# Values' matmuls in blocks of two key tiles, projection turns at units 3 and 11, score banks dealt by turns with work

**Profile.** The page is one execution under the profiler, slowest core; times in us unless marked ns, Lnnn a source line. Parts: engine busy times, 40 slices in busy tenths (PEclk is TensorE's granted clock), DMA queues, the critical chain, the costliest instruction groups (busy, mean ns, idle before and its releaser), DMA issues.

```text
span 754.0 us, 12441 instructions
## 1 busy us (share of the span) xinstructions
PE 686.3 (91%) x4501; PEld 170.7 (23%) x4501; DVE 658.6 (87%) x824; ACT 600.1 (80%) x1144; POOL 194.1 (26%) x350
## 2 busy tenths in 40 slices
PE   8989999999999999999899999999899988998751
PEld 4322212222222221222122221222111221122220
DVE  5388999999999999999999999999999999994367
ACT  4477888888888888888888888888888888889710
POOL 2400210320001416350241416441330013511413
PEclk9559999999999999999999999999999999999855
DMA  2740003342051103342062002342061000000401
GB/s 68 190 102 2 16 16 99 99 99 58 16 113 53 41 2 100 100 99 57 16 161 58 17 17 85 99 99 58 16 144 47 16 15 12 7 16 16 119 21 28
DMA packets 39513, 45.13 MB, mean 60 GB/s; under 512 B 7951, under 2 KB 22422, under 8 KB 39453
## 3 DMA queue, kind: packets, MB, share of 16 engines
q1 hardware_dynamic: 38444, 44.02, 22.1%
q10 hardware_dynamic: 1008, 0.33, 0.2%
HBM read 21.60 MB, written 22.74 MB: 59 GB/s over the span
## 4 chain that ended last, share of the span: by engine, by line
PE 51%; DVE 40%; issue 3%; ACT 3%; DMA 2%; POOL 0%; POOLq 0%; SPq 0%; DVEq 0%
DVE neg_max L992 34%; PE psum L592 19%; PE psum L539 17%; PE psum L576 5%; ACT probs L945 2%; PE psum L609 1%; DVE stats L1038 1%; PE psum L628 1%; DMA denom<-head_outputs 1%; DVE denom L1011 1%; PE psum L648 1%; PE psum L720 1%; PE psum L688 1%; PE psum L721 1%; PE psum L656 1%
## 5 line engine op out<-in xcount | busy, mean ns | idle before, releaser
L992 DVE TENSOR_REDUCE neg_max<-psum 128x1 f32<-128x1024 f32 x488 | 577.6, 1216 | 40.0 <-PE psum L539 35.6
L945 ACT ACTIVATE probs<-psum 128x512 f32<-128x512 f32 x1024 | 536.3, 602 | 91.7 <-PE psum L576 91.4
L576 PE MATMUL psum<-q_stack,k_stack 53*128 53x512 bf16 x1024 | 333.3, 387 | 9.9 <-ACT probs L945 5.8
L539 PE MATMUL psum<-k_stack,q_stack 51*128 51x512 bf16 x976 | 289.8, 384 | 29.3 <-DVE neg_max L992 15.9
L592 PE MATMUL psum<-probs,v_stage 128*32 128x512 f32 x2048 | 275.7, 612 | 0.0
L539 PEld LDWEIGHTS psum<-k_stack,q_stack 51*128 51x128 bf16 x976 | 58.5, 94 | 334.2 <-DVE neg_max L992 250.4
L1319 POOL TENSOR_TENSOR shift_parts<-neg_max,zeros 128x16 bf16<-128x16 f32 x32 | 7.0, 220 | 395.7 <-DVE neg_max L992 379.0
L576 PEld LDWEIGHTS psum<-q_stack,k_stack 53*128 53x128 bf16 x1024 | 72.6, 93 | 104.0 <-ACT probs L945 95.6
L592 PEld LDWEIGHTS psum<-probs,v_stage 128*32 128x32 f32 x2048 | 40.8, 108 | 70.8 <-issue 60.4
L1346 POOL TENSOR_TENSOR v_stage<-v_full,bias_all 128x32 f32<-128x32 f32 x128 | 27.1, 251 | 5.8 <-DVE k_parts L1202 5.8
L885 ACT ACTIVATE heads_sb<-psum 128x512 f32<-128x512 f32 x32 | 19.1, 597 | 6.0 <-PE psum L592 5.3
(11 more groups left out here) (133 smaller groups left out, 344.0 us busy)
## 6 DMA issues: line engine op xcount, KB each, us to landing
head_outputs<-heads_sb SPq DMA_DIRECT2D x32, 256.0 KB, 2.0
q_stack<-query_rows SPq DMA_DIRECT2D x30, 192.0 KB, 4.9
k_stack<-key_rows_scratch SPq DMA_DIRECT2D x30, 192.0 KB, 5.9
query_rows<-q_parts SPq DMA_DIRECT2D x18, 256.0 KB
key_rows_scratch<-k_parts SPq DMA_DIRECT2D x18, 256.0 KB
x_res<-in_x SPq DMA_DIRECT2D x4, 512.0 KB, 6.9
x_in<-in_x SPq DMA_DIRECT2D x3, 512.0 KB, 4.6
numer<-head_outputs SPq DMA_DIRECT2D x3, 512.0 KB, 4.7
```

The source lines that it names most:

```text
L539: mm = nc.tensor.matmul(max_slot(k)[:, kh, :], q_stack[rows, slot, head // 2, q0:q0 + 128], k_stack[rows, slot, head // 2, kh * 512:(kh + ...
L576: nc.tensor.matmul(ring(exp_turn(h, 2 * k + n)), k_stack[rows, slot, head // 2, kt * 128:(kt + 1) * 128], q_stack[rows, slot, head // 2, q ...
L945: nc.scalar.activation(probs[:, k, n, :], ring(exp_turn(h, 2 * k + n)), ACT.Exp)\
L992: nc.vector.tensor_reduce(neg_max[:, h % 2, column:column + 1], max_slot(k), op=ALU.max, axis=AX.XY, negate=True).then_inc(max_taken, 1)
```

**Starting point.**

| what | before |
|---|---|
| time, median of 3 runs | 755.75 us (754.79 to 756.57) |
| the profiled execution's own time | 755.82 us |
| its span | 754.0 us |
| TensorE matmul (PE) busy | 686.3 us (91%) |
| VectorE (DVE) busy | 658.6 us (87%) |
| ScalarE (ACT) busy | 600.1 us (80%) |
| GpSimd (POOL) busy | 194.1 us (26%) |
| chain that ended last | PE 51%, DVE 40%, issue 3%, ACT 3% |
| mean granted TensorE clock | 0.947 of full speed |

**Reference program.**

```python
q, k, v = proj(Wq, bq), proj(Wk, bk), proj(Wv, bv)      # (B=4, L=1024, H=16, hd=8)
scores = jnp.einsum('bqhd,bkhd->bhqk', q, k) / scale
scores = scores + bias[None, :, None, :]
attn = jax.nn.softmax(scores, axis=-1)
out = jnp.einsum('bhqk,bkhd->bqhd', attn, v).reshape(B, L, D)
x = layernorm(x + out @ Wo.T + bo)
...
x = layernorm(x + mxfp4_pseudo_quant(x, delta_act) @ mxfp4_pseudo_quant(weight, delta_w).T + bias)
```

**Modification.** It has four parts. The values' matmuls of two key tiles are issued together, behind every fourth unit (k = 1, 5, 9, 13), instead of one key tile behind every odd unit. The projection turns follow units 3 and 11 instead of 6 and 12. The three banks of the ring are dealt in the order of turns that have work, where before a projection turn without work still had a bank counted for it. And ScalarE copies the head sums behind unit 2 instead of unit 3.

```diff
-OWN_AT = (6, 12)
+OWN_AT = (3, 11)
 OWN_TURNS = len(OWN_AT)
 
 
-def exp_turn(h, e):
-
-    passed = sum(e >= 2 * (k + 1) for k in OWN_AT) if h < HALVES - 1 else 0
-    return h * (EXPS + OWN_TURNS) + e + passed
-
-
-def own_turn(h, n):
-
-    return h * (EXPS + OWN_TURNS) + 2 * (OWN_AT[n] + 1) + n
-
-
-EXP_TURNS = {exp_turn(h, e): (h, e) for h in range(HALVES) for e in range(EXPS)}
-OWN_TURN_AT = {own_turn(h, n): (h, n) for h in range(HALVES - 1) for n in range(OWN_TURNS)}
-ROW_TURNS = HALVES * EXPS + (HALVES - 1) * OWN_TURNS
-assert ROW_TURNS % 3 == 0 and len(EXP_TURNS) + len(OWN_TURN_AT) == ROW_TURNS
-
-
-def own_work(h, n, first, last):
-
+def own_work(b, h, n):
+
+    first, last = b == 0, b == B - 1
     return (not last, not last, not first, not last, not last, not first and n == 0, not first, False)[h]
 
 
-def occupant(turn, first, last):
-
-    p = turn - 3
-    while p >= 0 and p not in EXP_TURNS:
-        h, n = OWN_TURN_AT[p]
-        if own_work(h, n, first, last):
-            return p
-        p -= 3
-    return p if p >= 0 or not first else None
+def turns_in_order():
+
+    for b in range(B):
+        for h in range(HALVES):
+            for k in range(PAIRS):
+                yield b, h, "exp", 2 * k
+                yield b, h, "exp", 2 * k + 1
+                if k in OWN_AT and own_work(b, h, OWN_AT.index(k)):
+                    yield b, h, "own", OWN_AT.index(k)
+
+
+TURNS = list(turns_in_order())
+TURN_AT = {turn: n for n, turn in enumerate(TURNS)}
...
-            def wait_bank(b, turn, first, last):
-
+            def wait_bank(turn):
+
+                if TURN_AT[turn] < 3:
+                    pe.wait_ge(max_taken, LEAD)
+                    return
+                b, h, kind, n = TURNS[TURN_AT[turn] - 3]
                 nb, tb = b + 1, b - 1
-                p = occupant(turn, first, last)
-                if p is None:
-                    pe.wait_ge(max_taken, LEAD)
-                elif p < 0:
-                    pe.wait_ge(probs_ready, b * ROW_EXPS + p + 1)
-                elif p in EXP_TURNS:
-                    h, e = EXP_TURNS[p]
-                    pe.wait_ge(probs_ready, b * ROW_EXPS + h * EXPS + e + 1)
-                else:
-                    h, n = OWN_TURN_AT[p]
-                    if h == 0:
-                        pe.wait_ge(xT_copied, 2 * nb + n + 1)
-                    if h == 1:
-                        pe.wait_ge(q_copied, 2 * (nb - 1) + n + 1)
-                    if h == 2:
-                        pe.wait_ge(o_copied, 2 * tb + n + 1)
-                    if h == 3:
-                        pe.wait_ge(k_copied, 2 * (nb - 1) + n + 1)
-                    if h == 4:
-                        pe.wait_ge(v_copied, 2 * nb + n + 1)
-                    if h == 5:
-                        pe.wait_ge(xqT_copied, tb + 1)
-                    if h == 6:
-                        pe.wait_ge(f_copied, 2 * tb + n + 1)
-
-            def exp_half(h, k, n):
+                if kind == "exp":
...
-                            wait_bank(b, exp_turn(h, 2 * k + n), first, last)
-                            exp_half(h, k, n)
-                        if k == 1 or k == 3:
-                            if h > 0:
-                                weigh_values(b, h - 1, KT - 2 + k // 2)
-                            elif not first:
-                                weigh_values(tb, HALVES - 1, KT - 2 + k // 2)
-                        if k >= 5 and k % 2 == 1:
-                            weigh_values(b, h, (k - 5) // 2)
+                            wait_bank((b, h, "exp", 2 * k + n))
+                            exp_half(b, h, k, n)
+                        if k % HPS == 1:
+                            for kt in (0, 1):
+                                if k > HPS:
+                                    weigh_values(b, h, 2 * (k // HPS - 1) + kt)
+                                elif h > 0:
+                                    weigh_values(b, h - 1, KT - 2 + kt)
+                                elif not first:
+                                    weigh_values(tb, HALVES - 1, KT - 2 + kt)
                         if last and h == HALVES - 1 and k == 12:
 
                             pe.wait_ge(max_taken, TOTAL_HALVES * PAIRS)
                             project_out(FIRST, psum[:, 0, :], LAST_TILES[FIRST])
                         if k in OWN_AT:
                             n = OWN_AT.index(k)
-                            if own_work(h, n, first, last):
-                                turn = own_turn(h, n)
-                                dst, half = ring(turn), (n * KT // 2, (n + 1) * KT // 2)
-                                wait_bank(b, turn, first, last)
+                            if own_work(b, h, n):
+                                dst, half = ring(b, h, "own", n), (n * KT // 2, (n + 1) * KT // 2)
+                                wait_bank((b, h, "own", n))
...
-                        if k == 3 and h > 0:
+                        if k == 2 and h > 0:
                             copy_heads(b, h - 1)
-                        if k == 3 and h == 0 and not first:
+                        if k == 2 and h == 0 and not first:
                             copy_heads(tb, HALVES - 1)
```

More of the change, by code:

```diff
@@ L254, in lead_excess, with ring @@
             return probs[:, m % PAIRS, 0, :]
-        def ring(turn):
-            return psum[:, 4 + turn % 3, :]
+        def ring(b, h, kind, n):
+            return psum[:, 4 + TURN_AT[b, h, kind, n] % 3, :]
         qk_loaded, vo_loaded = sem("qk_loaded"), sem("vo_loaded")
@@ L572, in exp_half @@
-            def exp_half(h, k, n):
+            def wait_bank(turn):
[3 more added lines that the diff above has]
+                b, h, kind, n = TURNS[TURN_AT[turn] - 3]
+                nb, tb = b + 1, b - 1
+                if kind == "exp":
+                    pe.wait_ge(probs_ready, b * ROW_EXPS + h * EXPS + n + 1)
+                elif h == 0:
+                    pe.wait_ge(xT_copied, 2 * nb + n + 1)
+                elif h == 1:
+                    pe.wait_ge(q_copied, 2 * (nb - 1) + n + 1)
+                elif h == 2:
+                    pe.wait_ge(o_copied, 2 * tb + n + 1)
+                elif h == 3:
+                    pe.wait_ge(k_copied, 2 * (nb - 1) + n + 1)
+                elif h == 4:
+                    pe.wait_ge(v_copied, 2 * nb + n + 1)
+                elif h == 5:
+                    pe.wait_ge(xqT_copied, tb + 1)
+                elif h == 6:
+                    pe.wait_ge(f_copied, 2 * tb + n + 1)
@@ L574, in exp_half @@
+            def exp_half(b, h, k, n):
                 slot, qh, kt, head = h // 2, h % 2, 2 * (k // HPS) + n, k % HPS
                 rows = slice(head % 2 * TILE, head % 2 * TILE + EXP_K)
-                nc.tensor.matmul(ring(exp_turn(h, 2 * k + n)), k_stack[rows, slot, head // 2, kt * 128:(kt + 1) * 128],
+                nc.tensor.matmul(ring(b, h, "exp", 2 * k + n), k_stack[rows, slot, head // 2, kt * 128:(kt + 1) * 128],
                                  q_stack[rows, slot, head // 2, qh * HALF:(qh + 1) * HALF], start=True, stop=True)\
@@ L944, in batch_row @@
                                 act.wait_ge(pv_done, (H - 1) * KT + 2 * (k // HPS) + 2)
-                            nc.scalar.activation(probs[:, k, n, :], ring(exp_turn(h, 2 * k + n)), ACT.Exp)\
+                            nc.scalar.activation(probs[:, k, n, :], ring(b, h, "exp", 2 * k + n), ACT.Exp)\
                                 .then_inc(probs_ready, 1)
-                        if k == 3 and h > 0:
+                        if k == 2 and h > 0:
                             copy_heads(b, h - 1)
-                        if k == 3 and h == 0 and not first:
+                        if k == 2 and h == 0 and not first:
                             copy_heads(tb, HALVES - 1)
@@ L953, in batch_row @@
                             n = OWN_AT.index(k)
-                            if own_work(h, n, first, last):
-                                src = ring(own_turn(h, n))
+                            if own_work(b, h, n):
+                                src = ring(b, h, "own", n)
                                 if h == 0:
```

**Estimate beforehand.** VectorE and TensorE were taken to hold each other through two score slots. New VectorE idle of 83 to 108 us, against at most 40.0 us and small work, plus turns, gave about +48 us: 803 us, 80% range 780 to 825.

**After the run.** Change in run time: +14.5%.

The changed kernel takes 866.09 us (median of 4 runs, 858.23 to 869.73) against 756.16 us: a ratio of 1.145, 95% interval 1.139 to 1.152. (756.16 us is the median of a list of four that holds one outlier of 1409.88 us; the interval leaves it out, and the median of the other three is 755.75 us.)

What follows compares the result with a forecast made beforehand.

Steps and rivals of the forecast that it cites:

- The loop: VectorE's reductions and TensorE's two score slots: 3.07 to 3.28 us against 2.39 us, 83 to 108 us new idle.
- The second key tile: In a values' matmul block on TensorE: the added key tile costs about 0.86 us.
- The projection turns: Projection work in the changed kernel: claimed to cost a few us.
- What stands against it: On VectorE: at most 40.0 us of today's idle time, mostly gone or absorbed, and some small work falling into new gaps.
- my +48 us: Whole kernel: the forecast's sum of new VectorE idle time, what offsets it, and projection turns, about +48 us.
- The other side: TensorE's total work holds VectorE; even spreading removes most of 40.0 us idle without new gaps; about 735 us; faster 0.05.

**Why the forecast of slower was right and its size too small.**

The main cause: a block of two key tiles holds TensorE 1.85 us between one unit's scores and the next unit's, with only two score slots, so VectorE waits 0.8 to 1.1 us behind nearly every block; and with more idle time left to TensorE (85.5 us ahead of the maximum matmuls, where it was 29.3) its clock falls. The block's wait and the slower cycles around it make about 61 of the 102 us by which the profiled span grew, the lowered clock about 41. With the blocks alone, on the old projection turns and banks, the kernel took 875.42 us against 755.90 before; with the blocks undone and the rest of the change kept, 774.13 us. The changed kernel took 866.09 us. Below, the full-clock span is the profiled span less (1 - granted clock) times the time, summed over the main part, an estimate: 752.9 us before, 813.8 us after.

**The loop, right.** I had added up the way from a reduction's end to the start of the third reduction behind it: start of the unit, its exponent matmuls, the block, the next unit's scores. That gave 3.07 to 3.28 us against two reductions in 2.39 us, and 83 to 108 us of new idle time for VectorE. A cycle of four units without projection turn or head copy measured 5.45 us; less two reductions it is 3.07 us, the lower of my two figures, and 0.68 us in each of 122 cycles are 83 us. Its parts are about 0.1 us, 0.53 us from the unit to the block, 1.85 us of block and 0.64 us until the reduction starts. I had left open whether ScalarE holds up the last exponent matmul; in ordinary cycles it does not, and halving ScalarE's exponents left the cycle at 5.44 us.

**The second key tile, right.** I gave it 0.86 us more; TensorE was held 1.85 us instead of 1.00.

**The projection turns, mis-sized.** I gave them "a few us". Behind unit 1, where head copy and turn follow the block, and behind unit 9, where a turn follows, cycles last longer than ordinary ones. A turn costs about 0.55 us there (at full clock 6.08 us with it and 5.54 without behind unit 9, 6.28 and 5.71 behind unit 1). Over these 63 cycles, 38 of them with a turn, turns and head copies make some 30 us, low clock taken off, an estimate from the cycles' lengths. ScalarE is part of it: the copy of a turn's result stands in its queue ahead of the next exponents, whose banks TensorE then waits for; with the exponents halved the cycles with a turn took 5.5 us. Halving them brought the full-clock span down by 21 us, some 4 us of which fall behind the last maximum reduction, where only exponents and values' matmuls are left.

**What stands against it, about as I had it.** I took off at most 40.0 us of earlier idle time and a little VectorE work that would hide in the new gaps. I gave that work and the turns no figures of their own, so my +48 us followed from a middle value of the loop only in the rough. From the starts of the values' matmuls, low clock taken off, 127 cycles of four units last 658 us before and 720 us after. With undisturbed cycles of 4.78 us before and ordinary ones of 5.44 us after, that is about 84 us of loop, less about 51 us of what had disturbed the cycles before, plus about 29 us for turns and head copies, all estimates. So the full-clock span grew by about 61 us where my sum said 48: the loop came out at its low end, the turns well above "a few us".

**The clock, missing.** This is the step that put the time outside my range of 780 to 825 us. My sum had no term for the clock. Without saying why, it took TensorE at full clock, as it had been throughout the main part before (granted clock 1.00 from 80 to 700 us). After the change it fell to 1.2 GHz 24 times. Ahead of a fall the trace mostly shows TensorE waiting twice in a cycle for about half a microsecond; a block of 1.92 us lasts up to 3.6 us in a fall. The low clock takes 42.6 us of the profiled span of 856.4 us, where it took 1.1 us of the span before; without it the time would have come out within my range (813.8 us of span, an estimate). Filling the waits with 444 idle matmuls cut that to 22.2 us and the kernel's time from 866.09 to 835.17 us, with VectorE's wait behind a block unchanged at 0.83 us. The four executions of the changed kernel say the same: 858.23 us at a clock of 0.908, 869.73 us at 0.894.

The Trainium skill, "TensorE: Matmul & The Clock Gate", section "A second HAM failure mode: psum-queue depth-cycling", describes a kernel whose matmuls cycle through PSUM banks with brief idle moments between groups, and whose clock then swings between its two levels. By that rule, this case's trace agrees: falls behind waits of 0.45 and 0.62 us, and none in the main part of the kernel before. The same page, section "Terms", reckons the penalty as the time at reduced clock times the share of the clock that is lost. By that reckoning too the runs agree: the spans less that penalty come out at 813.8, 811.1 and 813.3 us for the changed kernel, the blocks alone and the one with filled waits, which were 856.4, 875.6 and 835.5 us as measured.

**The other side, wrong.** The strongest way to a faster kernel was that TensorE's total work holds VectorE and even spreading helps. TensorE did save something, 0.15 us in each block (1.85 us where two single key tiles held it 2.00), and could not use it, because it waits for a slot.

What stays open: what exactly in TensorE's activity decides on a fall, since the filled waits still left about half of the low clock, and since the kernel with the blocks alone lost 64.5 us to it with no more idle time ahead of its maximum matmuls (86.8 us) than the changed kernel (85.5 us, and 42.6 us lost); and which of the two, the turns' place or the banks, costs 18 us (774.13 against 755.90 us) where the values' matmuls stay single. The head copy moved with the blocks in both runs that part the change, so its share is not shown apart; behind unit 1, cycles with the copy and no turn lasted 5.71 us at full clock against 5.45 us, which over 31 cycles would be some 8 us, an estimate.

**What to carry to other kernels.**

Where an in-order engine feeds another through two slots, its longest stretch of other work between two feeds must fit into what the slots cover: here 2.39 us of reductions just covered a way of 2.42 us with 1.00 us of values' matmuls in it, and not one of 3.07 us with 1.85 us. Fewer and longer blocks save switches on an engine that is not short of time, and spend the slack that counts. When a change leaves TensorE waiting more often, price the clock as well: here it was two fifths of the loss.

**What the runs showed of the hardware.**

- In a kernel whose TensorE waited twice for about half a microsecond in cycles of 5.45 us (0.45 and 0.62 us ahead of one fall), its clock fell to half 24 times in 736 us; in the kernel before it stayed at full speed from 80 to 700 us. Not every such pair of waits was followed by a fall.
- Low clock and time went together almost one for one: between the fastest and the slowest execution of the changed kernel (858.23 us at 0.908, 869.73 us at 0.894), 0.014 of mean clock, 12 us of some 860, stood for 11.5 us of time.
- Two key tiles of four side-by-side float32 matmuls, 32 columns each, held TensorE 1.85 us where one held it 1.00 us: the second costs 0.85 us, and issuing the two together saves about 0.15 us, an estimate (twice 1.00 less 1.85).
